# Two layer norms' reciprocal square roots: from a VectorE iteration to a GpSimd power

## Chip, cores and metric

One core of a Trainium2 chip. The metric is the device time of one execution in microseconds (us), as the median of several runs. A profiled execution of the same program gives the trace from which all rows below are taken.

## What is computed

One transformer block over x of 32 batches, 256 tokens, 128 features, all in 32-bit floats:

```python
m = mean(x); v = var(x)                       # over the 128 features
h = (x - m) / sqrt(v + 1e-5) * (1 + ca) + sa  # first layer norm, modulated
q, k, v = h @ Wq.T + bq, h @ Wk.T + bk, h @ Wv.T + bv      # 16 heads of 8
scores = where(|i - j| window of 128, q @ k.T, 0) * 8 ** -0.5
x = x + ga * (softmax(scores) @ v)
h = layernorm(x) * (1 + cb) + sb              # second layer norm, same form
gate = softmax(h @ w_gate.T); top 2 of 8 experts
x = x + gb * sum over the two experts of cw * (gelu(h @ W1 + b1) @ W2 + b2)
```

The reciprocal square root of v + 1e-5 is needed once per token and layer norm.

## The kernel before

Every engine has its own instruction list, written by hand; engines wait for each other on semaphores, and each engine works its list in order. There is no planner.

**Setup.** GpSimd clears big tiles (`k_diag` L579, `v_slot` L583), makes masks and identities, and ends with count POOL_SETUP of `s_pool0`. VectorE first computes a sigmoid (L742 to L744), then the terms of the first chunk's layer norm (`layer_terms(0)`), copies weights, splits the biases (L927 to L947), computes `layer_terms(1)` and packs the first chunk's keys and queries (`pack`, L799).

**Attention stage.** The work is cut in 16 chunks (T) of 2 batches, and 128 groups (G) of 4 heads: 4 groups per batch (B), 8 per chunk. Each engine runs a function `slot` once per group; s is the slot's number in its chunk, j that in its batch. 16 slots are one body; the first and the last body are written out, the six between are a loop, so that every second chunk from chunk 3 to 11 ends at the loop's branch. 15 more slots drain the pipeline. In slot G TensorE computes the scores of group G (4 heads, `pS1`, L1365 and L1368), adds the negated row maxima to the queries (L1413 and L1416, which wait for VectorE's `nshift` of group G-1), computes the shifted scores of group G-2 (`pS2`, L1377) and weighs the values of group G-3 (L1398, after GpSimd's masks). In most slots it also projects a piece of the next chunk's keys or queries (L1330, L1335), which ScalarE rounds (`rounded`, L1173) and VectorE packs. VectorE takes the row maximum of each of the four heads (`maxima(0)` to `maxima(3)`, L979), then writes `nshift` (L1040). Score bank h of 2 is free again when the maximum of two heads before is taken. ScalarE takes the exponentials (L1207). GpSimd copies `e_arg` (L632), masks the probabilities (L640, L642), scatters token rows to the experts by indirect DMA (L656) and does products of the attention output.

Between the maxima VectorE has small work. For the second layer norm of batch B-2: statistics and mean in the batch's slot j = 1, the first guess of the reciprocal square root ahead of `maxima(3)` in j = 2, three Newton steps (after `nshift` in j = 2, then ahead of `maxima(1)` and of `maxima(2)` in j = 3), and the offset (-mean times rstd) ahead of `maxima(3)` in j = 3. For the first layer norm of chunk T+2: statistics in slot s = 4, mean, guess and three Newton steps in s = 5, offset ahead of `maxima(1)` in s = 6. ScalarE applies both (L1181 at the end of s = 6, L1250 at the end of j = 3). A guess and its three Newton steps are 12 dependent instructions on 128x4 or 128x2 values, each waiting for the one before:

```python
dve.tensor_scalar(out.bitcast(I32), half.bitcast(I32), 1, None, ALU.logical_shift_right).then_inc(sem, 1)
dve.wait_ge(sem, done + 2)
dve.tensor_scalar(out.bitcast(I32), out.bitcast(I32), -1.0, float(0x5F3759DF - 2 ** 31), ALU.mult, ALU.add).then_inc(sem, 1)
```

**Experts.** From 950 us on the tokens, sorted by expert, go through the feed-forward in 72 steps; results are scattered and summed. Nothing of it is touched.

Of the kernel before, what the change touches and what calls it, by code (L numbers as in the profile page):

```python
# [5 lines left out]
P = 128  # L6
# [3 lines left out]
I32 = mybir.dt.int32  # L10
ALU = mybir.AluOpType
# [9 lines left out]
GB = H // HG  # L21
# [28 lines left out]
POOL_SETUP = 35  # L50
# [29 lines left out]


NEWTON = 3
RSTD_STEPS = 3 + 3 * NEWTON


def rsqrt_guess(dve, sem, done, out, var, half):


    dve.tensor_scalar(half, var, EPS, None, ALU.add).then_inc(sem, 1)
    dve.wait_ge(sem, done + 1)  # L90
    dve.tensor_scalar(out.bitcast(I32), half.bitcast(I32), 1, None, ALU.logical_shift_right).then_inc(sem, 1)
    dve.wait_ge(sem, done + 2)
    dve.tensor_scalar(out.bitcast(I32), out.bitcast(I32), -1.0, float(0x5F3759DF - 2 ** 31), ALU.mult, ALU.add).then_inc(sem, 1)


def rsqrt_newton(dve, sem, done, k, out, half, tmp):

    done = done + 3 + 3 * k
    dve.wait_ge(sem, done)
    dve.tensor_tensor(tmp, out, out, ALU.mult).then_inc(sem, 1)  # L100
    dve.wait_ge(sem, done + 1)
    dve.scalar_tensor_tensor(out=tmp, in0=tmp, scalar=0.5, in1=half, op0=ALU.mult, op1=ALU.mult).then_inc(sem, 1)
    dve.wait_ge(sem, done + 2)
    dve.scalar_tensor_tensor(out=out, in0=tmp, scalar=-1.5, in1=out, op0=ALU.add, op1=ALU.mult).then_inc(sem, 1)
# [15 lines left out]
def build(nc, x, wq, bq, wk, bk, wv, bv, w_gate, w1, b1, w2, b2, cond, wmod, out):  # L120
    with ExitStack() as ctx:
# [58 lines left out]
        half_var = sb("half_var", [P, NT])  # L180
        r_tmp = sb("r_tmp", [P, NT])
# [45 lines left out]
        half_var2 = sb("half_var2", [P, NBLK])  # L227
        r_tmp2 = sb("r_tmp2", [P, NBLK])
# [200 lines left out]
        def _(sp):  # L429
# [141 lines left out]
        def _(pool):  # L571
# [997 lines left out]
```

## Time and profile before

| | |
|---|---|
| median of 3 runs | 1290.58 us (1287.94 to 1296.56) |
| profiled execution | 1292.85 us |
| its span, first to last instruction | 1291.1 us |
| mean granted TensorE clock | 0.957 |
| attention, first scores to last `nshift` | 60.9 to 904.7 us |
| expert stage | from about 950 us |

Busy time counts what an engine executes, not its waits. A number in brackets behind a row of the timeline is the engine's idle time ahead of it and what ended that.
A row by stretch gives start:end, its length, then busy us (and instructions) of TensorE's matmuls (PE), its weight loads (PEld), VectorE (DVE), ScalarE (ACT) and GpSimd (POOL), the granted TensorE clock, the DMA engines' busy share and GB/s. A row of a group gives line, engine, operation, tiles, shapes and count, then busy us and mean ns of one, then the idle time ahead of it.

### The profile page before, as it was taken

The page shows a single profiled execution, that of the slowest core. Times are in us where ns is not written, and L with a number is a line of the kernel's source. Part 1 is how long each engine was busy: PE and PEld are TensorE (multiplying, and loading weights), DVE is VectorE, ACT ScalarE, POOL GpSimd, SP SyncE. Part 2 cuts the span into 40 slices and gives each one's busy share as a digit, 9 for nine tenths or more (in the row PEclk, how much of TensorE's full clock was granted, in tenths as well). Part 3 has the DMA queues.
Part 4 walks back from the last instruction along what each step waited for, and adds up shares of the span by engine and source line. Part 5 has one row for each costly group of instructions (what it writes and reads, how often), then busy time and mean ns, then how long its engine had stood idle before and what let it go on. Part 6 is the DMA issues. An engine that isn't in the chain of part 4 may idle for free. (4 is left out here: it accounts for less than half of the span.)

```text
span 1291.1 us, 38758 instructions
## 1 busy us (share of the span) xinstructions
PE 1134.5 (88%) x12098; PEld 888.0 (69%) x12098; DVE 914.1 (71%) x3054; ACT 714.3 (55%) x1779; POOL 673.3 (52%) x1015
## 2 busy tenths in 40 slices
PE   1599999989979989997997999999349999999977
PEld 0477777766767767776775777767238888888852
DVE  6677888968869886886987889878354555554525
ACT  1256766656656665665665666666324555555520
POOL 7013455546545564664555555566734555555530
PEclk9799999989989998998998999999769999999989
DMA  1337432313324132241423234221153222222238
GB/s 38 53 63 197 80 63 78 70 42 65 60 55 89 47 67 48 65 84 44 73 48 61 52 86 70 41 59 46 34 174 101 66 72 68 66 71 63 67 108 307
DMA packets 239652, 98.12 MB, mean 76 GB/s; under 512 B 142240, under 2 KB 227816, under 8 KB 239496
## 3 DMA queue, kind: packets, MB, share of 16 engines
q1 hardware_dynamic: 228488, 73.86, 27.2%
q0 software_dynamic: 8704, 17.97, 4.0%
q10 hardware_dynamic: 2304, 4.20, 0.8%
q8 instruction: 99, 1.62, 0.5%
q14 instruction: 57, 0.47, 0.1%
HBM read 47.50 MB, written 31.70 MB: 61 GB/s over the span
## 5 line engine op out<-in xcount | busy, mean ns | idle before, releaser
L640 POOL TENSOR_SCALAR_AFFINE_SELECT probs<-probs 128x512 f32<-128x512 f32 x128 | 81.5, 637 | 313.6 <-ACT probs L1207 313.6
L718 POOL DMA_INDIRECT y_token<-y_out,dest x144 | 157.5, 1093 | 140.4 <-issue 79.0
L979 DVE TENSOR_REDUCE row_max<-pS1b 128x2 f32<-128x512 f32 x256 | 174.4, 681 | 58.7 <-PE pS1b L1368 56.4
L979 DVE TENSOR_REDUCE row_max<-pS1a 128x2 f32<-128x512 f32 x256 | 175.3, 685 | 48.2 <-PE pS1a L1368 44.8
L1207 ACT ACTIVATE probs<-pS2b 128x512 f32<-128x512 f32 x256 | 154.2, 602 | 81.8 <-PE pS2b L1377 81.5
L1365 PE MATMUL pS1a<-k_diag,q_pack 128*128 128x256 f32 x512 | 129.6, 333 | 40.4 <-issue 27.6
L1207 ACT ACTIVATE probs<-pS2a 128x512 f32<-128x512 f32 x256 | 154.4, 603 | 2.6 <-PE pS2a L1377 1.8
L1530 PEld LDWEIGHTS pO<-w_ring,hidT 128*128 128x128 f32 x1152 | 135.8, 192 | 20.0 <-issue 19.2
L656 POOL DMA_INDIRECT x_expert<-h_rows,row_i x128 | 130.1, 1017 | 34.8 <-issue 34.5
L1530 PE MATMUL pO<-w_ring,hidT 128*128 128x128 f32 x1152 | 145.0, 279 | 2.7 <-DVE y_sum L1141 2.1
L1398 PE MATMUL pO<-probs,v_slot 128*32 128x256 f32 x2048 | 136.9, 385 | 0.0
L1377 PE MATMUL pS2b<-q_shift,k_diag 128*128 128x256 f32 x512 | 125.4, 326 | 1.0 <-ACT probs L1207 0.8
L1365 PEld LDWEIGHTS pS1a<-k_diag,q_pack 128*128 128x128 f32 x512 | 79.1, 195 | 67.8 <-issue 38.0
L1377 PE MATMUL pS2a<-q_shift,k_diag 128*128 128x256 f32 x512 | 122.4, 321 | 0.0
L1281 ACT ACTIVATE y_out<-y_sum,row_gate 128x128 f32<-128x128 f32 x144 | 50.0, 394 | 124.8 <-DVE y_sum L1141 124.8
L1365 PE MATMUL pS1b<-k_diag,q_pack 128*128 128x256 f32 x512 | 117.0, 310 | 1.3 <-DVE row_max L979 1.3
L1212 ACT ACTIVATE q_shift<-pB 128x256 fp32r<-128x256 f32 x128 | 49.2, 385 | 120.1 <-PE pB L1416 118.8
L1365 PEld LDWEIGHTS pS1b<-k_diag,q_pack 128*128 128x128 f32 x512 | 79.3, 192 | 42.2 <-issue 36.7
L1108 DVE COPY w_ring<-experts 128x1156 f32 x72 | 55.3, 768 | 51.0 <-PE pO L1530 42.7
L1377 PEld LDWEIGHTS pS2b<-q_shift,k_diag 128*128 128x128 f32 x512 | 80.2, 197 | 1.8 <-ACT probs L1207 1.8
L642 POOL TENSOR_SCALAR_AFFINE_SELECT probs<-probs 128x512 f32<-128x512 f32 x128 | 81.4, 636 | 0.0
L1398 PEld LDWEIGHTS pO<-probs,v_slot 128*32 128x32 f32 x2048 | 56.0, 109 | 36.5 <-issue 2.9
(235 smaller groups left out, 2644.4 us busy)
## 6 DMA issues: line engine op xcount, KB each, us to landing
k_diag<-k_pack SPq DMA_DIRECT2D x64, 256.0 KB
xs<-x_expert SPq DMA_DIRECT2D x72, 130.0 KB, 2.3
fin_y<-y_token SPq DMA_DIRECT2D x16, 512.0 KB, 5.9
x_in<-in_L_attn_x_dram SPq DMA_DIRECT2D x16, 256.0 KB, 3.3
v_rows<-xn SPq DMA_DIRECT2D x16, 256.0 KB, 2.3
v_slot<-v_rows SPq DMA_DIRECT2D x32, 128.0 KB, 6.6
x_res<-in_L_attn_x_dram SPq DMA_DIRECT2D x32, 128.0 KB
experts<-in_L_ffn_W_dram SPq DMA_DIRECT2D x16, 256.0 KB, 4.7
```

Of the source, the lines that this page charges most:

```text
L640: pool.affine_select(out=pr[:, :, P:2 * P], in_=pr[:, :, P:2 * P], compare_op=ALU.is_ge, fill=0.0, base=0, pattern=[[0, HG], [-1, P]], cha ...
L642: pool.affine_select(out=pr[:, :, 2 * P:3 * P], in_=pr[:, :, 2 * P:3 * P], compare_op=ALU.is_ge, fill=0.0, base=-1, pattern=[[0, HG], [1, P]],
L656: pool.indirect_dma_start(x_expert[:, :], bass.IndirectOffsetOnAxis(ap=row_i[:, b, k, e:e + 1], axis=0), h2_rows[:, b, e, k, :], None).the ...
L718: pool.indirect_dma_start(y_token[:, :], bass.IndirectOffsetOnAxis(ap=dest[:, (u - 1) % SU, k:k + 1], axis=0), y_out[:, (u - 1) % 2, k, :] ...
L979: dve.tensor_reduce(row_max[:, g % 2, h, :], pS1[h % 2][:, :].rearrange("p (k j) -> p k j", k=NBLK), AX_X, ALU.max).then_inc(s_red, 1)
L1108: dve.tensor_copy(w_ring[:, r, :], experts[:, bass.ds(e, 1), :].rearrange("p o n -> p (o n)")).then_inc(s_w, 1)
L1207: act.activation(probs[:, g % 2, h, :], pS2[h % 2][:, :], ACT.Exp).then_inc(s_exp, 1)
L1281: act.activation(y_out[:, q, k, :], y_sum[:, q, k, :], ACT.Copy, scale=row_gate[:, (u - 1) % SU, k:k + 1]).then_inc(s_yout, 1)
L1365: pe.matmul(pS1[h % 2][:, k * S:(k + 1) * S], q_pack[:, par, s, k * P:(k + 1) * P], k_diag[:, par, s, h, :], start=(k == 0), stop=False, s ...
L1377: last = pe.matmul(pS2[h % 2][:, k * S:(k + 1) * S], k_diag[:, g2 // CG, g2 % CG, h, k * P:(k + 1) * P], q_shift[:, g % 2, :], start=True, ...
L1398: last = pe.matmul(pO[SLOT * h:SLOT * h + SLOT, 0:S], v_slot[:, g3 // CG, k, g3 % CG, h, :], probs[:, (g - 3) % 2, h, k * S:(k + 1) * S], ...
L1530: last = pe.matmul(pO[:, k * E:(k + 1) * E], hidT[:, q, c, k * P:(k + 1) * P], w, start=(c == 0), stop=(c == HC - 1))
```

## The change

Both guesses and all Newton steps leave VectorE. GpSimd adds the epsilon and raises to the power -0.5 by one `tensor_tensor` against a tile of -0.5, which a new clear fills (so all counts of `s_pool0` move by one). The first chunk's power stands ahead of GpSimd's big clears, the second chunk's ahead of the clear of `nshift`. In the slots the power of chunk T+2 follows the masks in s = 5 and that of batch B-2 follows them in j = 2, each ahead of the scatters. VectorE keeps the statistics, the mean and the offset; the chunk's offset moves in s = 6 from ahead of `maxima(1)` to behind `maxima(2)`.

```diff
-POOL_SETUP = 35
+POOL_SETUP = 36
+POOL_POWER = 5
-def rsqrt_guess(dve, sem, done, out, var, half):
-def rsqrt_newton(dve, sem, done, k, out, half, tmp):
...
@@ gpsimd, setup
+            pool.memset(minus_half[:, :], -0.5).then_inc(s_pool0, 1)
+            pool.wait_ge(s_pool0, POOL_POWER)
+
+            def layer_power(t):
+                apart(pool, s_aggr, NT * (t + 1))
+                apart(pool, s_xn, NT * t)
+                apart(pool, s_off, t)
+                pool.tensor_scalar(var_eps[:, :], mean_var[:, :, 1], EPS, None, ALU.add).then_inc(s_rstd, 1)
+                apart(pool, s_rstd, 2 * t + 1)
+                pool.tensor_tensor(rstd[:, :], var_eps[:, :], minus_half[:, :], ALU.pow).then_inc(s_rstd, 1)
+
+            def batch_power(B):
+                apart(pool, s_aggr2, NBLK * (B + 1))
+                apart(pool, s_n2, NBLK * B)
+                pool.tensor_scalar(var_eps2[:, :], mean_var2[:, :, 1], EPS, None, ALU.add).then_inc(s_rstd2, 1)
+                apart(pool, s_rstd2, 2 * B + 1)
+                pool.tensor_tensor(rstd2[:, :], var_eps2[:, :], minus_half[:, 0:NBLK], ALU.pow).then_inc(s_rstd2, 1)
+            layer_power(0)
             pool.memset(bias_lhs[:, :, :, :], 0.0).then_inc(s_pool0, 1)
             pool.memset(k_diag[:, :, :, :, :].bitcast(F32).rearrange("p a g h i -> p (a g h i)"), 0.0).then_inc(s_pool0, 1)
...
+            layer_power(1)
             pool.memset(nshift[:, :, :, :, :].bitcast(F32).rearrange("p b k h s -> p (b k h s)"), 0.0).then_inc(s_pool0, 1)
...
@@ gpsimd, slot, behind the masks
+                if s == 5 and live(T + 2, CHUNKS):
+                    layer_power(T + 2)
+                if g % GB == 2 and live(GB * it + g // GB - 2, NB):
+                    batch_power(GB * it + g // GB - 2)
...
@@ vector, slot
-                if j == 3 and live(B - 2, NB):
-                    batch_newton(B - 2, 1)
...
-                if s == 6 and live(T + 2, CHUNKS):
-                    layer_offset(T + 2)
                 if live(G, GROUPS):
                     maxima(1)
...
-                    batch_newton(B - 2, 2)
-                    layer_guess(T + 2)
                 if live(G, GROUPS):
                     maxima(2)
...
-                if j == 2 and live(B - 2, NB):
-                    batch_guess(B - 2)
+                if s == 6 and live(T + 2, CHUNKS):
+                    layer_offset(T + 2)
...
-                    layer_newton(T + 2, 0)
-                    batch_newton(B - 2, 0)
-                    layer_newton(T + 2, 1)
-                    layer_newton(T + 2, 2)
```

## Rows read from the trace of the kernel before

**Rows 1.** The page, part 1: busy time of each engine
```profile
PE 1134.5 (88%) x12098; PEld 888.0 (69%) x12098; DVE 914.1 (71%) x3054; ACT 714.3 (55%) x1779; POOL 673.3 (52%) x1015
```

**Rows 2.** Busy time by stretch: slots 3, 6, 7 and the sum of chunk 8's slots
```profile
506.63:514.07 7.44, 7.44 (x120) 5.86 (x118) 6.85 (x25) 4.98 (x12) 3.50 (x6) 1.00 0.36 39
...
525.75:533.42 7.67, 6.56 (x81) 4.76 (x80) 7.26 (x30) 5.08 (x13) 4.70 (x7) 1.00 0.53 118
533.42:540.07 6.65, 5.52 (x51) 4.13 (x51) 5.89 (x24) 4.71 (x11) 3.36 (x7) 1.00 0.08 24
...
sum 51.92, PE 49.68 PEld 38.13 DVE 44.38 ACT 34.62 POOL 30.72; mean PE 6.21 PEld 4.77 DVE 5.55 ACT 4.33 POOL 3.84
```

**Rows 3.** List of waits, 100 to 950 us: total us, times, longest
```profile
POOL probs L640 <- ACT probs L1207: 295.0, 121, 8.8
...
PE pS1a L1365 <- issue: 27.6, 10, 3.3
...
PE pB L1413 <- DVE nshift L1040: 23.0, 29, 1.2
```

**Rows 4.** Timeline of TensorE and VectorE, 519 to 540 us (start, us)
```profile
519.64 0.28 PE L1368 MATMUL pS1a<-neg,identb 128*128 128x256 bf16 x1
519.68 0.36 PE L1413 MATMUL pB<-q_pack,ident_r 128*128 128x256 f32 x1
...
532.07 0.28 PE L1368 MATMUL pS1a<-neg,identb 128*128 128x256 bf16 x1
...
532.48 0.68 DVE L979 TENSOR_REDUCE row_max<-pS1b 128x2 f32<-128x512 f32 x1
...
533.42 0.39 PE L1413 MATMUL pB<-q_pack,ident_r 128*128 128x256 f32 x1 [1.06 <-DVE nshift L1040]
...
539.24 0.28 PE L1368 MATMUL pS1a<-neg,identb 128*128 128x256 bf16 x1
```

**Rows 5.** VectorE's groups by line: busy us, mean ns, idle before
```profile
L100 DVE TENSOR_TENSOR r_tmp<-rstd 128x2 f32<-128x2 f32 (+1 forms) x144 | 32.1, 223 | 0.8
...
L102 DVE SCALAR_TENSOR_TENSOR r_tmp<-r_tmp,half_var 128x2 f32<-128x2 f32 (+1 forms) x144 | 24.4, 170 | 5.0
L104 DVE SCALAR_TENSOR_TENSOR rstd<-r_tmp,rstd 128x2 f32<-128x2 f32 (+1 forms) x144 | 23.8, 165 | 5.0
...
L93 DVE TENSOR_SCALAR rstd<-rstd 128x2 int32<-128x2 int32 (+1 forms) x48 | 13.2, 275 | 1.6
L91 DVE TENSOR_SCALAR rstd<-half_var 128x2 int32<-128x2 int32 (+1 forms) x48 | 12.8, 267 | 1.7
...
L89 DVE TENSOR_SCALAR half_var<-mean_var 128x2 f32<-128x2 f32 (+1 forms) x48 | 12.0, 250 | 0.1
```

**Rows 6.** GpSimd's groups by line, and one row of its timeline
```profile
L632 POOL TENSOR_SCALAR e_arg<-nshift 128x8 f32<-128x8 f32 x128 | 32.3, 252 | 49.9 <-DVE nshift L1040 46.8 <-issue 1.4
...
L671 POOL TENSOR_TENSOR o_rows<-o_rows,o_tmp 128x288 f32<-128x288 f32 x32 | 25.7, 803 | 7.3 <-POOL o_tmp L666 6.7
...
L687 POOL TENSOR_SCALAR token_id<-token_id 128x4 f32<-128x4 f32 x32 | 7.4, 230 | 4.6 <-POOL h_rows L685 3.9
...
513.28 0.64 POOL L640 TENSOR_SCALAR_AFFINE_SELECT probs<-probs 128x512 f32<-128x512 f32 x1 [3.44 <-ACT probs L1207]
```

**Rows 7.** Timeline of the setup: GpSimd, VectorE, TensorE
```profile
16.82 3.51 POOL L583 MEMSET v_slot<- 128x4096 f32 x1
...
7.93 12.48 DVE L742 TENSOR_SCALAR c_exp<-c_exp 128x128 f32<-128x128 f32 x1 [7.81 <-ACT c_exp L1161]
...
22.70 0.38 DVE L758 BATCH_NORM_AGGREGATE mean_var<-stats 128x2 f32<-128x6 f32 x4
...
33.58 0.16 DVE L927 TENSOR_SCALAR bias_row<-bias_row 12x32 f32<-12x32 f32 x1
...
60.93 0.76 PE L1365 MATMUL pS1a<-k_diag,q_pack 128*128 128x256 f32 x2 [7.78 <-DMA k_diag<-k_pack]
```

**Rows 8.** Timeline of the drain: GpSimd, VectorE
```profile
918.63 0.97 POOL L656 DMA_INDIRECT x_expert<-h_rows,row_i  x1 [3.54 <-issue]
...
918.14 0.16 DVE L825 SCALAR_TENSOR_TENSOR mean_off<-mean_var,rstd 128x2 f32<-128x2 f32 x1
```

More of the change, by code:

```diff
@@ L79, in over_groups @@
         slot(BODIES, g)
-NEWTON = 3
-RSTD_STEPS = 3 + 3 * NEWTON
-def rsqrt_guess(dve, sem, done, out, var, half):
[L89 to L93, printed above, removed]
-def rsqrt_newton(dve, sem, done, k, out, half, tmp):
[L98 to L104, printed above, removed]
 def over_steps(eng, step):
@@ L179, in build @@
         rstd = sb("rstd", [P, NT])
-        half_var = sb("half_var", [P, NT])
-        r_tmp = sb("r_tmp", [P, NT])
+        var_eps = sb("var_eps", [P, NT])
+        minus_half = sb("minus_half", [P, NT])
         mean_off = sb("mean_off", [P, NT])
@@ L758, in layer_mean @@
                     dve.bn_aggr(mean_var[:, a, :], stats[:, a, :]).then_inc(s_aggr, 1)
-            def layer_guess(t):
-                dve.wait_ge(s_aggr, NT * (t + 1))
-                after(dve, s_xn, NT * t)
-                rsqrt_guess(dve, s_rstd, RSTD_STEPS * t, rstd[:, :], mean_var[:, :, 1], half_var[:, :])
-            def layer_newton(t, k):
-                rsqrt_newton(dve, s_rstd, RSTD_STEPS * t, k, rstd[:, :], half_var[:, :], r_tmp[:, :])
             def layer_offset(t):
-                dve.wait_ge(s_rstd, RSTD_STEPS * (t + 1))
+                dve.wait_ge(s_rstd, 2 * (t + 1))
                 dve.scalar_tensor_tensor(out=mean_off[:, :], in0=mean_var[:, :, 0], scalar=-1.0, in1=rstd[:, :],
@@ L775, in layer_terms @@
                 layer_mean(t)
-                layer_guess(t)
-                for k in range(NEWTON):
-                    layer_newton(t, k)
                 layer_offset(t)
@@ L1010, in slot @@
                     gate_sums(B - 3)
-                if j == 3 and live(B - 2, NB):
-                    batch_newton(B - 2, 2)
-                if s == 5 and live(T + 2, CHUNKS):
-                    layer_guess(T + 2)
                 if live(G, GROUPS):
@@ L1027, in slot @@
                     batch_stats(B - 2, b)
-                if s == 5 and live(T + 2, CHUNKS):
-                    layer_newton(T + 2, 0)
                 if j == 0 and live(B - 2, NB):
@@ L1048, in slot @@
                     batch_mean(B - 2)
-                if j == 2 and live(B - 2, NB):
-                    batch_newton(B - 2, 0)
                 if s == 4 and live(T + 2, CHUNKS):
                     layer_stats(T + 2, par, it + 1)
-                if s == 5 and live(T + 2, CHUNKS):
-                    layer_newton(T + 2, 1)
-                    layer_newton(T + 2, 2)
             over_groups(dve, slot)
```

25 lines of the change are left out of this document (9 added, 16 removed).

## Prediction

> **What bounds the kernel now.** I read the page's busy line first: TensorE 88%, VectorE 71%, GpSimd 52% of the span [rows 1]. That is an average over three stages; the change touches the setup (to 61 us), the attention stage (61 to 905 us) and its drain (to 940 us), and nothing of the expert stage. So the question is who waits for VectorE in the attention stage. That stage repeats exactly: one chunk is 8 slots, and I cut the chunk at the starts of TensorE's matmul of L1413, one per slot. In slot 3 TensorE is busy all of its 7.44 us, so what VectorE does there is free. In slots 6 and 7 it is busy 6.56 of 7.67 and 5.52 of 6.65 us: these are the only holes, and they are all of the 2.24 us by which the chunk's 51.92 us exceed the 49.68 busy [rows 2]. Their owner is in the list of waits: L1413 waits for `nshift` (VectorE, L1040) 29 times for 23.0 us, while GpSimd's long waits are for ScalarE, so GpSimd has time [rows 3]. The timeline shows the mechanism. When VectorE keeps pace, L1413 follows the last score matmul by 0.04 us (519.64 to 519.68). At slot 6's end it follows by 1.35 us (532.07 to 533.42), since VectorE reached its fourth maximum only at 532.48, having just finished the three `guess` steps; at slot 7's end it is 0.83 us (539.24 to 540.07); the starts of L1413 are the edges of the stretches [rows 2, 4].
>
> Ends of matmuls are modelled, so some waiting hides inside "busy". I therefore also compared each start-to-start distance with the shortest for the same pair of lines. Per chunk this gives lateness owed to VectorE of 0.26 in slot 5, 0.29 + 1.31 in slot 6 and about 0.38 + 0.45 + 0.79 in slot 7: 3.5 us. The pattern stands in chunks 2, 4, 6, 8, 10, 12 and nearly in 1, 13, 14. In the chunks 3, 5, 7, 9, 11, which end at the loop's branch, slot 7's end is taken by TensorE's own 5 to 6 us of "issue" (27.6 us in 10 waits [rows 3]), and only the first 1.9 us are VectorE's.
>
> **Part 1: what leaves VectorE.** 12 instructions for each of 16 chunks and 32 batches, 576 in all, six lines of 32.1 + 24.4 + 23.8 + 13.2 + 12.8 + 12.0 = 118.3 us busy and some 14 us of gaps among them [rows 5]. Per chunk that is 36 instructions, some 7 us of the 44.38 us that VectorE is busy [rows 2]. Only those ahead of a late maximum count. Slots 1 to 4 are bound by TensorE: gain nothing there, hidden by its own work. In slots 5 to 7 VectorE runs without a gap, and loses there the layer's guess and three Newton steps (0.8 + 0.5 + 1.4 us) and the batch's (1.2 + 0.5 + 0.6 + 0.5): 5.5 us against 3.5 us of lateness. So the lateness mostly goes, and the next thing late is a chain, not a sum: the projection piece that ScalarE rounds, then VectorE packs (1.1 us), then three small operations, two maxima (0.6 each) and `nshift` (0.17). Laying slot 7 out anew from L1413's start, the pack begins at 2.65 us (ScalarE's rounding keeps its distance), the fourth maximum at 4.7, `nshift` is there at 5.6, where TensorE alone would be ready at 5.0: 0.6 us stay. For slot 6 the same gives 6.25 against 6.06: 0.2 stay. Gain: 3.5 - 0.8 = 2.7 us in each of 6 full chunks, 2.0 to 2.4 in chunks 1, 13 and 14, 1.7 in each of the 5 before a branch: 16.2 + 6.6 + 8.5 = 31 us. Bounds: 20 (only the holes of the windows, less the 0.8, and 1.0 in the chunks at a branch) and 40 (nothing stays). In the last chunk (867 to 905 us, no projections) the guess and Newton steps stand ahead of `nshift` in four slots: 2.5 us (1 to 4).
>
> **Part 2: what GpSimd gets.** Two instructions per power, 48 powers. The addition costs 0.25 us, as `e_arg` does (252 ns), with a dependent pair's 0.3 us gap behind it. The power itself no row shows. Below it lies a 128x4 operation at 0.23 us; above it I take the dearest ordinary one, 128x288 at 0.80 us, and I allow that a power is software of many steps per element: 0.2 to 3 us, and I take 0.8, nearer the small shapes since a partition has only 2 or 4 elements [rows 6]. With the waits ahead of it a power occupies the queue some 1.5 us. Behind it stand the scatters L656 and the masks L640/L642 of the next slot. GpSimd idles 3.44 us ahead of slot 3's mask [rows 6], and 2.3 and 2.9 us in the two like rows of slots 6 and 7; three powers per chunk add 4.5 us to 30.72 busy of 51.92 [rows 2]. So they are covered; uncovered they would cost 1.5 us each, 72 us. Would VectorE wait for the result? The batch's power can start when the mask of slot 2 ends, 0.4 us into slot 3; its offset comes after the third maximum of slot 3, some 4 us later. The layer's has the second half of slot 5 and all of slot 6 up to its third maximum, to which its offset moves; ScalarE needs `xn`'s offset only at that slot's end. Powers up to about 3 us cost nothing; edits of counts and tile names are nothing either.
>
> **Part 3: the setup, where both engines are ordered anew.** GpSimd's first power now stands ahead of the big clears and waits for VectorE's statistics; behind it are the clears of `k_diag` and `v_slot`, 18 us of GpSimd's time from 2.6 us on. Before, VectorE's first addition was started at 7.93 us and took 12.48 us, to 20.41: it ended just after the `v_slot` clear, where GpSimd first paused [rows 7]. So that addition was shut out by GpSimd's clears. Now GpSimd is idle then: addition, reciprocal, product, statistics (2.7 us, up to the end of L758 at 23.08 [rows 7]) end at about 10.8, the first power at 12, and the clears run 12 to 30.5 instead of 1.7 to 20.4. VectorE is 13 us ahead and meets them later: at 19.7 it reaches L927, again an SBUF-to-SBUF `tensor_scalar` (0.16 us at 33.58 when nothing stood against it [rows 7]). If this one is shut out too, it ends at 30.5 and the setup gains 3 us; if not, the second power, behind all of GpSimd's clears and small setup work (reached at 24.9 before, at 35 now), holds `layer_offset(1)` and the packs queued behind it until 36, where they stood at 41.7, and the gain is 5.7 us. I take 3, range -4 to 6. POOL_SETUP is reached at 39 instead of 26, ahead of the 60.93 at which the first scores start [rows 7].
>
> The Trainium skill, "SBUF — State Buffer", section "Who interferes with whom", says that copies, casts and `tensor_scalar` of VectorE may take the port pair shared with GpSimd and that who issues first keeps the other out for the whole instruction; by that rule, with which the 12.48 us agree, L927 is shut out and the 3 us stand, against 5.7 without it.
>
> **Part 4: the drain.** The last two batches' 12 steps stand bare on VectorE (915.5 to 918.1, 930.2 to 933.0), and a scatter of GpSimd followed the one before after 3.54 us instead of 0.3 [rows 8], just when that row of small operations ended. But batch powers queue behind two scatters of 1.0 us. I count 2 us (-1 to 4).
>
> **Sum.** 31 + 2.5 + 3 + 2 = 38.5 us. The profiled execution took 1292.85 us (span 1291.1), so 1254.3; the median of the runs, 1290.58, lies 2.3 us lower: 1252. I forecast 1253 us.
>
> **Rivals.** (a) A power costs more than its cover. From 3 us VectorE waits for offsets; from about 5 us GpSimd itself is the bound, since (51.92 - 30.72 - some 4 us of gaps) / 3 = 5.7, less 0.6 for the addition and its gap. At 6 us a chunk becomes 30.7 + 4 + 3 x 6.6 = 54.5 us, the gain is gone and 2.6 x 16 = 42 us are lost: 1333 us. At 4 to 5 us it comes out near 1285, the same. For it: no row prices a power. Against: 2 or 4 elements per partition. (b) VectorE's time was not the bound: the lateness reappears because another chain ends there (ScalarE's rounding and exponentials, busy 5.08 and 4.71 us in slots 6 and 7 [rows 2]), so that only half of the 31 us comes: 1268 us. For it: ScalarE has the normalising of four blocks at slot 6's end. Against: it idles 2.6 us of slot 6's 7.67. (c) The first power pays once for fetching code. GpSimd's queue and VectorE stand some 6 us longer at 11 us, the clears end at 36.5, L927 with them, and the setup loses 3 us instead of gaining 3: 1259 us, inside the range. The Trainium skill, "GPSIMD Engine Reference", section "Instruction dispatch", has about 6 us for the first call of a freshly loaded kernel; no row of this trace shows such a call. (d) The change doesn't shorten VectorE's list: it still has as many instructions, or the power is emitted as several: 1291 us.
>
> **Chances.** Forecast (1242 to 1264) 0.64, with (c) in it at 0.1; (b) or another half gain (1264 to 1277) 0.17; (a) mild or (d), within 1%, 0.08; (a) dear, slower, 0.07; more than forecast, 0.04. 1% is 13 us, about what a measurement of this kernel can tell. The range goes to 1240 and 1275: it holds the bounds 20 and 40 of part 1 together with -4 and 6 of part 3. Faster 0.85, same 0.08, slower 0.07.
>
> **What would show it.** Per power: one instruction of 128x2 or 128x4 on GpSimd of under 3 us. Slots 6 and 7 of a full chunk: 6.2 and 5.6 us instead of 7.67 and 6.65, slot 3 unchanged at 7.44. Setup: L742 well under 1 us, L927 of over 5 us, first scores at 57 to 58 instead of 60.9. Wrong would be: VectorE idle ahead of L770 or L825 for `rstd`, masks L640 waiting for nobody, or holes of slot 7 as long as before with ScalarE named.

## The result, and the profile after

The kernel after takes 1276.14 us (median of 4 runs, 1272.59 to 1277.89) against 1289.54 us for the kernel before beside it: 13.4 us faster. The ratio over the runs side by side is 0.9879, 95% interval 0.9841 to 0.9916 (the two medians alone give 0.9896). The forecast was 1253 us with a range of 1240 to 1275: the sign is right, the size is about a third of what was forecast, and the time lies just outside the range.

The profiled execution took 1272.59 us (span 1270.8), 20.3 us of span less than the one before (1291.1). That is more than the medians say: the profiled execution of before lies 3.3 us over the median of its runs here, the one of after 3.6 us under its own. The expert stage, which no edit touches, ranges from 338.1 to 346.9 us among the profiled executions of this study. So I take stages, not totals, from traces, and above all the slots of the attention stage, which repeat within 0.1 us from one full chunk to the next.

The page of the kernel after, part 1, against [rows 1]:

```profile
PE 1106.7 (87%) x11975; PEld 889.9 (70%) x12098; DVE 823.1 (65%) x2478; ACT 710.8 (56%) x1779; POOL 722.3 (57%) x1112
```

(123 of TensorE's matmul records are missing from this trace, its 12098 weight loads are all there; so I compare its distances, not its busy time.) VectorE has exactly 576 instructions and 91 us less, GpSimd 97 more (48 additions, 48 powers, the constant) and 49 us more. GpSimd's groups by line (busy us, mean ns, idle before):

```profile
L569 POOL TENSOR_TENSOR rstd<-var_eps,minus_half 128x2 f32<-128x2 f32 x32 | 23.1, 722 | 4.2
L562 POOL TENSOR_TENSOR rstd<-var_eps,minus_half 128x4 f32<-128x4 f32 x16 | 16.7, 1046 | 2.1
L567 POOL TENSOR_SCALAR var_eps<-mean_var 128x2 f32<-128x2 f32 x32 | 7.3, 228 | 0.1
```

A power costs 0.72 us for 128x2 and 1.05 us for 128x4 (0.8 was taken, 0.2 to 3 allowed). The doubled width costs 0.32 us more.

The busy time by stretch, same columns as [rows 2]: slots 6 and 7 of chunk 8, and the chunk's sum (the eight distances have the medians 5.83, 7.15, 7.44, 5.60, 6.07, 6.77, 5.92, 5.52 us over six full chunks, together 50.30):

```profile
513.51:520.28 6.77, 6.13 (x80) 4.73 (x80) 5.53 (x20) 4.18 (x10) 5.46 (x9) 1.00 0.60 133
520.28:526.20 5.92, 5.24 (x50) 4.15 (x51) 4.77 (x15) 5.39 (x15) 4.46 (x7) 1.00 0.09 27
...
sum 50.36, PE 47.92 PEld 38.24 DVE 38.90 ACT 34.39 POOL 34.03; mean PE 5.99 PEld 4.78 DVE 4.86 ACT 4.30 POOL 4.25
```

Slot 3 is still 7.44 us, as forecast. Slot 6 went from 7.67 to 6.77 (6.25 forecast), slot 7 from 6.65 to 5.92 (5.6 forecast): the chunk gained 1.62 us, not 2.7. The wait that was to go is smaller, not gone; the list of waits, 100 to 950 us, against [rows 3]:

```profile
PE pB L1377 <- DVE nshift L1009: 14.9, 28, 1.1
```

L1377 is the old L1413. It still waits for `nshift` 28 times, for 14.9 us instead of 23.0. The timeline of chunk 8 shows why; GpSimd (POOL), VectorE (DVE) and TensorE, in order of time within each engine (start, us):

```profile
518.76 0.64 POOL L634 TENSOR_SCALAR_AFFINE_SELECT probs<-probs 128x512 f32<-128x512 f32 x1 [0.53 <-ACT probs L1171]
...
525.41 0.63 POOL L636 TENSOR_SCALAR_AFFINE_SELECT probs<-probs 128x512 f32<-128x512 f32 x1
...
518.83 0.58 DVE L760 SCALAR_TENSOR_TENSOR mean_off<-mean_var,rstd 128x4 f32<-128x4 f32 x1
519.34 0.68 DVE L958 TENSOR_REDUCE row_max<-pS1b 128x2 f32<-128x512 f32 x1
520.05 0.17 DVE L1009 SCALAR_TENSOR_TENSOR nshift<-row_max,nfloor 128x8 fp32r<-128x8 f32 x1
...
525.67 0.39 DVE L1009 SCALAR_TENSOR_TENSOR nshift<-row_max,nfloor 128x8 fp32r<-128x8 f32 x1
...
520.28 0.39 PE L1377 MATMUL pB<-q_pack,ident_r 128*128 128x256 f32 x1 [0.48 <-DVE nshift L1009]
...
526.20 0.38 PE L1377 MATMUL pB<-q_pack,ident_r 128*128 128x256 f32 x1 [0.68 <-DVE nshift L1009]
```

Read the ends. The offset of slot 6 (L760) takes 0.58 us where the shortest of its kind takes 0.15, and ends at 519.41, with the mask L634 (519.40). `nshift` of slot 7 takes 0.39 instead of 0.17 and ends at 526.06, with the mask L636 (526.04). It is so in nearly every chunk: 13 of the 14 offsets are stretched and end with L634; of the 17 `nshift` of the kernel that take 0.3 us or more, 15 end with L636. Both operations stand directly ahead of what L1377 waits for. The excesses, 0.43 and 0.22 us, are three quarters of the 0.84 us by which the two slots exceed the forecast.

The setup did what part 3 said (VectorE, GpSimd and TensorE, against [rows 7]):

```profile
7.81 0.23 DVE L740 TENSOR_SCALAR c_exp<-c_exp 128x128 f32<-128x128 f32 x1 [7.68 <-ACT c_exp L1125]
...
20.82 10.02 DVE L906 TENSOR_SCALAR bias_row<-bias_row 12x32 f32<-12x32 f32 x1
...
11.16 1.05 POOL L562 TENSOR_TENSOR rstd<-var_eps,minus_half 128x4 f32<-128x4 f32 x1
...
27.30 3.50 POOL L576 MEMSET v_slot<- 128x4096 f32 x1
...
58.04 0.77 PE L1329 MATMUL pS1a<-k_diag,q_pack 128*128 128x256 f32 x2 [7.87 <-DMA k_diag<-k_pack]
```

The addition that took 12.48 us takes 0.23; L906 (the old L927) is shut out in its place, 10.02 us for 12x32 elements, and ends at 30.84 with the clear of `v_slot` (30.80). The first power takes 1.05 us like all others. The first scores start at 58.04 instead of 60.93, the first `nshift` 2.65 us earlier than before.

The drain got longer: from the last `nshift` to the end of the expert table 44.35 us before, 47.33 after. GpSimd there, against [rows 8]:

```profile
891.92 1.09 POOL L654 DMA_INDIRECT x_expert<-h_rows,row_i  x1 [0.17 <-issue]
896.39 0.97 POOL L654 DMA_INDIRECT x_expert<-h_rows,row_i  x1 [3.38 <-issue]
897.40 0.25 POOL L567 TENSOR_SCALAR var_eps<-mean_var 128x2 f32<-128x2 f32 x1
897.73 0.72 POOL L569 TENSOR_TENSOR rstd<-var_eps,minus_half 128x2 f32<-128x2 f32 x1
898.65 1.07 POOL L654 DMA_INDIRECT x_expert<-h_rows,row_i  x1 [0.20 <-issue]
```

The second scatter still waits 3.38 us, though VectorE has no row of small operations any more: it stood idle from 894.3 to 898.49 waiting for `rstd`. The power is behind that wait and ahead of the next scatter.

### The profile page after: what moved, and what is told of

Same layout as the page of the kernel before. It is cut to its first block, busy times and chain, and to the rows that moved or that the text cites. A ratio compares the mean times of both kernels' runs of the same rounds, so it can differ in the third digit from the quotient of the medians.

```text
span 1270.8 us, 37851 instructions
## 1 busy us (share of the span) xinstructions
PE 1106.7 (87%) x11975; PEld 889.9 (70%) x12098; DVE 823.1 (65%) x2478; ACT 710.8 (56%) x1779; POOL 722.3 (57%) x1112
## 3 DMA queue, kind: packets, MB, share of 16 engines
q8 instruction: 99, 1.62, 0.5%
## 4 chain that ended last, share of the span: by engine, by line
PE 51%; issue 16%; DVE 9%; DMA 9%; POOL 7%; ACT 3%; DVEq 1%; SPq 1%; POOLq 1%; ACTq 0%
PE pO L1362 6%; DMA y_token<-y_out,dest 6%; PE pPa L1299 5%; PE pS1a L1329 5%; PE pS1b L1329 5%; PE pS2a L1341 4%; PE pS2b L1341 4%; PE pPb L1299 4%; DVE row_max L958 2%; PE pO L1494 2%; PE pS1b L1332 2%; PE pB L1422 2%; PE pS1a L1332 2%; DMA fin_y<-y_token 2%; POOL x_expert L654 2%
## 5 line engine op out<-in xcount | busy, mean ns | idle before, releaser
L716 POOL DMA_INDIRECT y_token<-y_out,dest x144 | 154.0, 1070 | 144.7 <-issue 76.5
L634 POOL TENSOR_SCALAR_AFFINE_SELECT probs<-probs 128x512 f32<-128x512 f32 x128 | 81.3, 635 | 227.8 <-ACT probs L1171 227.8
L786 DVE SCALAR_TENSOR_TENSOR q_pack<-rounded,low_mask,pPb 128x512 fp32r<-128x512 f32 x64 | 70.6, 1103 | 24.9 <-ACT rounded L1137 24.8
```

What stands on the lines that cost most here:

```text
L634: pool.affine_select(out=pr[:, :, P:2 * P], in_=pr[:, :, P:2 * P], compare_op=ALU.is_ge, fill=0.0, base=0, pattern=[[0, HG], [-1, P]], cha ...
L716: pool.indirect_dma_start(y_token[:, :], bass.IndirectOffsetOnAxis(ap=dest[:, (u - 1) % SU, k:k + 1], axis=0), y_out[:, (u - 1) % 2, k, :] ...
L786: dve.scalar_tensor_tensor(out=dst, in0=rounded[:, n, :, :].bitcast(F32), scalar=low_mask[:, n:n + 1], in1=pP[n][:, :].rearrange("p (c n) ...
```

## The experiments

The kernels ran in three groups, each on one chip beside the kernel before, to which its ratios belong (they are taken over the runs side by side, so they differ a little from the quotient of the medians): again to setup by Newton (before: 1289.22 us), batches only to short masks (1290.18), joined and combine ahead (1290.65). Slots are medians of the full chunks that end at no branch; "stage" is from the first to the last `nshift`, "drain" as above.

| kernel | median us | ratio, interval | first scores | slot 6 | slot 7 | chunk | stage | drain |
|---|---|---|---|---|---|---|---|---|
| before | 1289.54 | | 60.93 | 7.67 | 6.64 | 51.92 | 838.84 | 44.35 |
| after | 1276.14 | 0.9879, 0.9841 to 0.9916 | 58.04 | 6.77 | 5.92 | 50.30 | 817.97 | 47.33 |
| again | 1275.95 | 0.9881, 0.9851 to 0.9911 | 57.08 | 6.77 | 5.92 | 50.30 | 819.38 | 47.62 |
| offset early | 1269.25 | 0.9841, 0.9820 to 0.9862 | 56.87 | 6.56 | 5.92 | 50.10 | 815.90 | 47.43 |
| power first in drain | 1274.14 | 0.9882, 0.9855 to 0.9910 | 57.87 | 6.77 | 5.93 | 50.30 | 817.49 | 48.13 |
| setup by Newton | 1277.64 | 0.9919, 0.9897 to 0.9940 | 59.39 | 6.79 | 5.91 | 50.30 | 819.13 | 47.43 |
| batches only | 1277.00 | 0.9895, 0.9856 to 0.9934 | 59.26 | 6.87 | 5.91 | 50.41 | 820.08 | 47.49 |
| layers only | 1288.55 | 0.9994, 0.9974 to 1.0015 | 56.97 | 7.73 | 6.32 | 51.67 | 835.79 | 44.30 |
| three powers | 1278.41 | 0.9918, 0.9891 to 0.9945 | 62.05 | 6.71 | 5.71 | 49.99 | 820.30 | 50.94 |
| short masks | 1260.58 | 0.9776, 0.9731 to 0.9822 | 57.43 | 6.29 | 5.92 | 49.82 | 811.08 | 46.05 |
| joined | 1266.47 | 0.9810, 0.9782 to 0.9837 | 57.68 | 6.56 | 5.92 | 50.12 | 813.81 | 46.22 |
| combine ahead | 1271.56 | 0.9858, 0.9831 to 0.9885 | 57.84 | 6.56 | 6.10 | 50.23 | 814.01 | 46.44 |

**Again.** The kernel after without an edit.

> The changed kernel once more, beside the three variants. The profiled executions gave a gain of 20 us (span 1291.1 to 1270.8), the medians 13 us (1289.5 to 1276.1). If the profile stands for all executions, the ratio comes out near 0.985 and full chunks again at 50.2 to 50.4 us with slots 6 and 7 at 6.77 and 5.92 us. If the executions outside the profile lose something that it doesn't show, the ratio stays at 0.989 or above.

The same slots to 0.01 us and the drain within 0.3 us; the gain of 13.3 us stands. The executions behind such a median differ by as much as some of the effects below: five of the six took 1274.73 to 1276.54 us, one 1264.92. So the slots carry the argument, and the medians only support it.

**The offset early.** In slot 6 the layer's offset stands ahead of the second maximum instead of the fourth.

```diff
                 if live(G, GROUPS):
                     maxima(1)
+                if s == 6 and live(T + 2, CHUNKS):
+                    layer_offset(T + 2)
...
-                if s == 6 and live(T + 2, CHUNKS):
-                    layer_offset(T + 2)
```

> The chunk's offset moves in slot 6 from ahead of maxima(3) to ahead of the pack that follows maxima(1). Theory A (the offset on the path to nshift, stretched to 0.58 us by GpSimd's mask, is what slot 6 kept of its lateness): the offset takes 0.16 to 0.2 us, slot 6 falls from 6.77 to about 6.25 us, each of 14 chunks gains 0.5 us, the whole 7 us. Rival B (ScalarE's rounding or exponentials hold slot 6): slot 6 stays at 6.7 or more and the time doesn't move. Rival C (the mask then meets nshift instead of the offset): slot 6 at 6.5 to 6.6, gain 3 us.

Slot 6 fell by 0.21 us only, to the 6.56 of rival C. VectorE, GpSimd and TensorE at its end:

```profile
515.19 0.15 DVE L760 SCALAR_TENSOR_TENSOR mean_off<-mean_var,rstd 128x4 f32<-128x4 f32 x1
...
518.63 0.47 DVE L1009 SCALAR_TENSOR_TENSOR nshift<-row_max,nfloor 128x8 fp32r<-128x8 f32 x1
...
518.45 0.63 POOL L636 TENSOR_SCALAR_AFFINE_SELECT probs<-probs 128x512 f32<-128x512 f32 x1
...
519.16 0.39 PE L1377 MATMUL pB<-q_pack,ident_r 128*128 128x256 f32 x1 [0.27 <-DVE nshift L1009]
```

The offset takes 0.15 us there. But `nshift`, now earlier, meets the second mask and waits it out: 0.47 us, ending at 519.10 with L636 (519.08). The stretch moved on to the next operation; 0.30 of the 0.43 us came back. The median fell by 6.7 us, more than the 3 of rival C; see the open points.

**The power first in the drain.** In the last body the batch's power is issued one slot earlier, ahead of the first scatter.

```diff
-                if g % GB == 2 and live(GB * it + g // GB - 2, NB):
+                drain = isinstance(it, int) and it == BODIES
+                if g % GB == (1 if drain else 2) and live(GB * it + g // GB - 2, NB):
```

> Only in the drain, the power of the last two batches goes ahead of the scatters of slot j = 1 instead of behind them. Theory A (the drain grew by 3 us, 44.4 to 47.3 from the last nshift to the expert table, since the power queues behind a scatter that is held for 3.4 us): VectorE's wait of 4.1 us ahead of the offset goes, and the drain falls by 3 to 4 us to about 43.5. Rival B (the scatters are on the path themselves, so that they just come later by the power's 1.3 us): the drain stays within 1 us of 47.3.

No gain: 48.13 us, as rival B has it. The power ran at 891.38, the first scatter at 892.33 and the second at 896.64, 4.3 us after the first, as it was 4.5 in the kernel after and 4.6 before. So that wait follows the first scatter, whatever VectorE or the power do, and the power ahead of both merely pushed both.

**The setup by Newton.** The two reciprocal square roots of the setup go back to VectorE, so no power stands among GpSimd's clears; the loop keeps its powers.

```diff
-            layer_power(0)
...
-            layer_power(1)
...
                 layer_mean(t)
+                rsqrt_guess(dve, s_newt, RSTD_STEPS * t, rstd[:, :], mean_var[:, :, 1], half_var[:, :])
+                for k in range(NEWTON):
+                    rsqrt_newton(dve, s_newt, RSTD_STEPS * t, k, rstd[:, :], half_var[:, :], r_tmp[:, :])
                 layer_offset(t)
```

> The powers of chunks 0 and 1 are undone: VectorE's guess and Newton steps in the setup, no power ahead of GpSimd's clears; all powers of the slots stay. Theory A (the setup gains only since VectorE's first addition no longer runs against the clears): L742's addition takes 12.5 us again, the first scores start at 60.9 instead of 58.0, the first nshift comes 2.7 us later and the rest of the kernel is as changed: 2.7 us slower than the changed kernel. Rival B (the gain of the setup is that of 24 steps less): L742 short, first scores near 60.9 less 9.

VectorE and GpSimd of this kernel:

```profile
7.51 9.08 DVE L766 TENSOR_SCALAR c_exp<-c_exp 128x128 f32<-128x128 f32 x1 [7.38 <-ACT c_exp L1159]
...
19.25 1.34 DVE L90 TENSOR_SCALAR half_var<-mean_var 128x4 f32<-128x4 f32 x1
...
2.75 13.76 POOL L599 MEMSET k_diag<- 128x16384 f32 x1
...
17.06 3.51 POOL L603 MEMSET v_slot<- 128x4096 f32 x1
```

The first addition is shut out again, but only to the end of the first clear (16.59 against 16.51); in the kernel before it was kept out through the second too. The next `tensor_scalar` then waited for the second clear (20.59 against 20.57). The first scores started at 59.39, not at the 60.9 that I expected: later than in every kernel with single powers in the setup (56.87 to 58.04) and 1.5 us earlier than in the kernel before. Batches only, which has the setup of before, gives 59.26, and there too the addition ended with the first clear (9.22 us). So the start varies by 1.7 us for the same order, by whether the addition gets in between the two clears, and the setup's gain is 1.2 to 4.1 us rather than a firm 2.65. The run is 1.7 us slower than again.

**Batches only, layers only.** The kernel before with only the batch's, or only the layer's reciprocal square roots as powers.

```diff
+                if g % GB == 2 and live(GB * it + g // GB - 2, NB):
+                    batch_power(GB * it + g // GB - 2)
-                    batch_guess(B - 2)
-                    batch_newton(B - 2, 0)
-                    batch_newton(B - 2, 1)
-                    batch_newton(B - 2, 2)
```

```diff
+                if s == 5 and live(T + 2, CHUNKS):
+                    layer_power(T + 2)
-                    layer_guess(T + 2)
-                    layer_newton(T + 2, 0)
-                    layer_newton(T + 2, 1)
-                    layer_newton(T + 2, 2)
```

> Only the batch's reciprocal square roots (128x2) are powers on GpSimd; the layer's 12 steps stay on VectorE, and the setup is that of the kernel before. My theory: what counts is what stands directly ahead of the late matmul of L1413, not how much VectorE does. The batch's guess stands ahead of slot 6's fourth maximum, and its Newton steps are in slot 7, while the layer's steps lie earlier. So the chunk should be 50.1 to 50.6 us (50.30 with both, 51.92 before), with slot 7 at 5.9; first scores at about 61 as before, drain near 47 to 48, the run 1275 to 1279 us. Rival: the gain goes with VectorE's busy time, of which the batch's steps are about two thirds: a chunk near 50.9 us, slot 7 at 6.1 to 6.2, 1281 us.

> Only the layer's reciprocal square roots (128x4) are powers on GpSimd, those of the setup too; the batch's 12 steps stay on VectorE. My theory: the steps that count are the batch's, so the chunk stays at 51.3 to 51.9 us, with slot 7 at 6.6; first scores at 57 to 58, drain as before at 44 to 45: the run at 1282 to 1286 us, of which 3 us from the setup. Rival (gain goes with busy time, the layer's third): chunk 51.4, slot 6 shorter by 0.5, and 1280 us. Read from slots 6 and 7: by the first the layer's steps give under 0.3 us in either.

The batch's powers give 1.51 of the chunk's 1.62 us, the layer's 0.25 (slot 7 takes 0.3 of it, against my bound; in two of the six full chunks it takes nothing, 6.72 us). The layer's steps were a third of the work and lay far ahead of the late matmul. Layers only as a whole is no faster than before (0.9994; I had expected 1282 to 1286 us, theory and rival alike), though its profiled execution, the fastest of its ten at 1283.18 us, has a stage 3 us shorter and scores 4 us earlier. Its VectorE at the end of slot 6 shows what the guess's time is made of:

```profile
525.98 0.61 DVE L89 TENSOR_SCALAR half_var<-mean_var 128x2 f32<-128x2 f32 x1
526.63 0.56 DVE L91 TENSOR_SCALAR rstd<-half_var 128x2 int32<-128x2 int32 x1
527.22 0.17 DVE L93 TENSOR_SCALAR rstd<-rstd 128x2 int32<-128x2 int32 x1
```

Three equal operations take 0.61, 0.56 and 0.17 us: 14 of 32 of the first end with mask L653, 14 of 32 of the second with L655. About 0.8 us of the 1.3 us "cost" of the guess is time in which the masks hold it.

**Three powers.** Each power is computed three times, twice into a spare tile.

```diff
+                for n in range(2):
+                    pool.tensor_tensor(spare[:, n, :], var_eps[:, :], minus_half[:, :], ALU.pow).then_inc(s_more, 1)
                 pool.tensor_tensor(rstd[:, :], var_eps[:, :], minus_half[:, :], ALU.pow).then_inc(s_rstd, 1)
```

> Each power is computed three times, twice into a spare tile, so 2.1 us more of GpSimd for a layer and 1.44 us for a batch, 5.0 us more per chunk; nothing else changes. My theory: GpSimd's idle time (2.1 us ahead of slot 5's mask, 0.5 ahead of slot 6's, 0.9 ahead of slot 7's) and the slack behind the masks cover it: the chunk stays within 0.4 us of 50.30, the drain is 2.5 to 3.5 us longer, the setup 2 to 4 us, the run 4 to 10 us above that of the kernel after. Rival: the powers are what now ends last, so the gain missing is theirs: each chunk longer by 1.6 + 0.6 us or more (masks late one for one), the run 35 us or more above it.

4.9 us more of GpSimd per chunk, and the chunk is 0.31 us shorter; the run is 2.3 us over the kernel after, less than I expected. Slot 7 explains it (VectorE, GpSimd):

```profile
529.83 0.17 DVE L1015 SCALAR_TENSOR_TENSOR nshift<-row_max,nfloor 128x8 fp32r<-128x8 f32 x1
...
529.59 0.97 POOL L660 DMA_INDIRECT x_expert<-h_rows,row_i  x1 [0.30 <-issue]
...
530.81 0.66 POOL L640 TENSOR_SCALAR_AFFINE_SELECT probs<-probs 128x512 f32<-128x512 f32 x1
```

The masks came later than `nshift`, which now stood beside a scatter and took 0.17 us: slot 7 is 5.71 us instead of 5.92, just about the 0.22 us less. The further powers cost 4 us in the setup and 3.6 in the drain, where nothing covers them.

**Short masks.** On top of the offset early, GpSimd's masks cover 8 of each 128 columns; the rest of the triangular masking of the probabilities is left out.

```diff
-                    pool.affine_select(out=pr[:, :, P:2 * P], in_=pr[:, :, P:2 * P], compare_op=ALU.is_ge, fill=0.0,
-                                       base=0, pattern=[[0, HG], [-1, P]], channel_multiplier=1).then_inc(s_aff, 1)
+                    pool.affine_select(out=pr[:, :, P:P + 8], in_=pr[:, :, P:P + 8], compare_op=ALU.is_ge, fill=0.0,
+                                       base=0, pattern=[[0, HG], [-1, 8]], channel_multiplier=1).then_inc(s_aff, 1)
```

> The offset ahead of the second maximum as in the earlier run with it there, and GpSimd's two masks per slot cover only 8 of 128 columns each, so they take some 0.1 to 0.2 us instead of 0.64; the rest of the triangular masking of the probabilities is left out. My theory: slots 6 and 7 are still long because the last VectorE operation ahead of L1377 (the offset or nshift) is shut out of SBUF by a mask of GpSimd. Then nshift takes 0.17 us in both, slot 6 falls from 6.56 to 6.25 to 6.3 and slot 7 from 5.92 to 5.65 to 5.7, the chunk to 49.5 to 49.7, and stretched VectorE operations that end with a mask are gone. Rival: another chain (ScalarE's rounding or TensorE) ends there anyway: slots 6 and 7 stay at 6.5 to 6.6 and 5.9 with the wait turned to another engine.

Slot 6 fell to 6.29 us, as the theory asked (6.25 by the forecast). Slot 7 did not move. GpSimd's next operation, L664, had moved up to where the masks were; slot 7 of chunk 8, and of chunk 13, where it started 0.2 us later against `nshift` (VectorE, then GpSimd):

```profile
520.74 0.39 DVE L1009 SCALAR_TENSOR_TENSOR nshift<-row_max,nfloor 128x8 fp32r<-128x8 f32 x1
...
784.83 0.20 DVE L1009 SCALAR_TENSOR_TENSOR nshift<-row_max,nfloor 128x8 fp32r<-128x8 f32 x1
...
520.28 0.82 POOL L664 TENSOR_TENSOR o_tmp<-o_mask,e_shift 128x144 f32<-128x144 f32 x2
...
784.56 0.82 POOL L664 TENSOR_TENSOR o_tmp<-o_mask,e_shift 128x144 f32<-128x144 f32 x2 [0.16 <-issue]
```

L664 is two operations in a row. In chunk 8 `nshift` meets the second and ends with it (521.13 against 521.10), and the slot takes 5.92 us. In chunk 13 it starts 0.27 us behind L664 instead of 0.46, near the end of the first of the two, and takes 0.20; the slot takes 5.63 us, where the kernel after has 5.84 in this chunk. So slot 7 gives back these 0.2 us once `nshift` isn't held, and about 0.1 us over the forecast stays in a full chunk (5.71 with three powers).

This run also shows what the power itself does to VectorE. At the end of slot 6 `nshift` now starts just behind a power (VectorE, then GpSimd):

```profile
515.10 0.21 DVE L1009 SCALAR_TENSOR_TENSOR nshift<-row_max,nfloor 128x8 fp32r<-128x8 f32 x1
...
515.09 0.72 POOL L569 TENSOR_TENSOR rstd<-var_eps,minus_half 128x2 f32<-128x2 f32 x1
```

It is not held: beside 14 such powers of 0.72 us `nshift` took 0.17 to 0.21 us.

**Joined.** The offset early; the layer's statistics moved from slot 4's end to behind the third maximum of slot 5; and the drain's power between the first and the second scatter.

```diff
-                if s == 4 and live(T + 2, CHUNKS):
-                    layer_stats(T + 2, par, it + 1)
+                if s == 5 and live(T + 2, CHUNKS):
+                    layer_stats(T + 2, par, it + 1)
...
                         pool.indirect_dma_start(x_expert[:, :], bass.IndirectOffsetOnAxis(ap=row_i[:, b, k, e:e + 1], axis=0),
                                                 h2_rows[:, b, e, k, :], None).then_inc(s_sc, 16)
+                        if isinstance(it, int) and it == BODIES and g % GB == 1 and e == 0 and live(B + 2, NB):
+                            batch_power(B + 2)
```

> Three edits of places in the kernel after: the layer's offset ahead of slot 6's second maximum; the layer's statistics out of slot 4's end (where 0.85 us of them delay the first maximum of slot 5) to behind the third maximum of slot 5, their mean behind that slot's nshift; and in the drain the batch's power between the first and the second scatter, in the 3.4 us for which the second waits. My theory: slot 5 falls from 6.07 to 5.8 to 5.9 us, slot 6 stays at 6.56 and slot 7 at 5.92, so the chunk is 49.8 to 49.9; the drain falls from 47.4 to 46.2 to 46.8 us, if that wait isn't one that begins only with the scatter ahead of it; the run at 1263 to 1267 us. Rival: the statistics' move pushes the layer's power on GpSimd later and the masks of slot 6 with it, and slot 6 loses what slot 5 gains: chunk 50.1. Rival for the drain: the wait follows whatever stands ahead, and the drain stays at 47.4.

The drain fell to 46.22 us. GpSimd there:

```profile
887.36 1.09 POOL L654 DMA_INDIRECT x_expert<-h_rows,row_i  x1 [0.17 <-issue]
888.49 0.25 POOL L567 TENSOR_SCALAR var_eps<-mean_var 128x2 f32<-128x2 f32 x1
888.82 0.72 POOL L569 TENSOR_TENSOR rstd<-var_eps,minus_half 128x2 f32<-128x2 f32 x1
891.79 1.06 POOL L654 DMA_INDIRECT x_expert<-h_rows,row_i  x1 [2.25 <-issue]
```

The second scatter starts 4.43 us after the first, as without the power: the wait covered it. Slot 5 stayed at 6.06 us, against my 5.8 to 5.9. The statistics did hold something: in chunk 8's slot 5 the scores of the third head start 1.79 us into the slot in the kernel after and 1.61 here. But TensorE then waits for ScalarE's copy `h2T` (ScalarE, then TensorE's weight load):

```profile
507.08 0.38 ACT L1189 COPY h2T<-pO 128x256 f32<-128x256 f32 x1
...
507.67 0.62 PEld L1364 LDWEIGHTS pO<-probs,v_slot 128*32 128x32 f32 x16 [0.34 <-issue]
```

The weighing of the values (L1364) waits in this slot for `h2T`, for the masks and for the copy `oT`; the last two were done at 505.75 and 505.20, `h2T` at 507.46, and in all six full chunks the weight load starts 0.21 us behind it. Two chains ended at nearly the same time, and moving the one left the other. With 1266.47 us this is the fastest of the kernels that leave nothing out, 1.9% under the kernel before; its interval overlaps those of offset early and of combine ahead.

**Combine ahead.** The joined kernel with `o_tmp` and `o_rows` of GpSimd ahead of the masks in every fourth slot, to delay the masks as the further powers had.

```diff
+                if g % GB == 3 and live(GB * it + g // GB - 1, NB):
...
+                    for k in range(NBLK):
...
+                    pool.tensor_tensor(rows, rows, o_tmp[:, :, :, :].rearrange("p k h v -> p (k h v)"),
+                                       ALU.add).then_inc(s_f2, 1)
                 if live(G - 2, GROUPS):
                     apart(pool, s_exp, HG * (G - 1))
```

> The joined kernel, and in every fourth slot GpSimd's combining of the batch (o_tmp and o_rows, 0.83 + 0.80 us) stands ahead of the masks instead of behind them, so that slot 7's masks start about 0.7 to 0.9 us later, as they did with three powers. My theory (a GpSimd operation issued first holds SBUF's shared port pair against nshift): the masks now start after nshift, nshift takes 0.17 to 0.2 us instead of 0.39, slot 7 falls from 5.92 to 5.65 to 5.75 us and the chunk to 49.6; the run 2 to 3 us under the joined kernel. Rival: the two-input additions of GpSimd ahead of the masks hold nshift or the offset as the masks did: slot 7 stays at 5.9 or becomes longer, with the stretched operation ending with o_rows.

The rival came true, and my theory missed. The masks were late enough (524.49), but (VectorE, GpSimd):

```profile
523.95 0.61 DVE L1011 SCALAR_TENSOR_TENSOR nshift<-row_max,nfloor 128x8 fp32r<-128x8 f32 x1
...
523.74 0.79 POOL L643 TENSOR_TENSOR o_rows<-o_rows,o_tmp 128x288 f32<-128x288 f32 x1 [0.28 <-POOL o_tmp L638]
524.49 0.64 POOL L649 TENSOR_SCALAR_AFFINE_SELECT probs<-probs 128x512 f32<-128x512 f32 x1
```

`nshift` waits out `o_rows` (both end at 524.53 to 524.56). Slot 7 is 6.10 us, and the run 5 us slower than the joined one.

## Why the prediction was wrong, by its own steps

**What bounds the kernel: right.** The holes of slots 6 and 7 were VectorE's and slot 3 didn't move. By the profiled executions the kernel is 20.3 us faster and its attention stage 20.9 us shorter.

**Part 1: the residue was mis-sized.** This is the step that failed. It laid the slots out anew with each remaining operation at its short duration (0.17 for `nshift`, 0.15 for the offset) and let 0.2 and 0.6 us stay, 0.8 in all. What stayed is 1.9: slot 6 0.52 more, slot 7 0.32 more, and the 0.26 of slot 5, which were charged to VectorE alone. Slot 5 stayed at 6.05 to 6.08 us in every kernel: VectorE's statistics of the layer hold it, and when they are moved ScalarE's copy `h2T` does. Of the 0.52 and 0.32, GpSimd's masks are 0.43 and 0.22, shown by the ends of the operations, by short masks (slot 6 at 6.29) and by three powers and chunk 13 of short masks (slot 7 at 5.71, and 5.63 for 5.84). The 0.2 us that are left of the two have no owner here. So all of part 1 but the last chunk brought 19.3 us instead of 31. That is under its lower bound of 20, which by its own terms is only 18: nine chunks at 2.24 - 0.8, and five at 1.0. The trace had it already. [rows 5] give the guess's lines 250 to 275 ns in the mean, and the timeline of the kernel before has them at the end of slot 6 (VectorE, GpSimd):

```profile
531.30 0.16 DVE L89 TENSOR_SCALAR half_var<-mean_var 128x2 f32<-128x2 f32 x1
531.49 0.49 DVE L91 TENSOR_SCALAR rstd<-half_var 128x2 int32<-128x2 int32 x1
532.02 0.55 DVE L93 TENSOR_SCALAR rstd<-rstd 128x2 int32<-128x2 int32 x1
...
531.92 0.63 POOL L642 TENSOR_SCALAR_AFFINE_SELECT probs<-probs 128x512 f32<-128x512 f32 x1
```

The third ends at 532.57 with the mask's 532.55; alone each takes 0.16 to 0.17. I booked all 1.2 us as work that leaves. The work left, the masks stayed, and whoever stands in that place next waits for them: that is a wait in the place of the one removed, and it was no rival of the list. An operation that is held costs nothing where nobody waits for it: in the kernel before, `nshift` of slot 5 already took 0.39 us (525.23), ending with mask L640, and L1413 was not later for it; in the kernel after it takes 0.17 there, and the slot is as long. Of the rivals, (b) or another half gain (1264 to 1277 us) holds the median at its far end, but (b)'s owner, ScalarE, shows in slot 5 alone; in slots 6 and 7 it was the masks.

The Trainium skill, "SBUF — State Buffer", section "Who interferes with whom", was used for the setup alone. The same section says that a VectorE operation with two inputs in SBUF contends with a GpSimd operation that reads SBUF, whichever starts first; `nshift` and the offset are such operations and the masks read `probs`. The traces agree: 0.17 becomes 0.39 us, 0.15 becomes 0.58. For the power they don't: it reads SBUF too, and `nshift` beside it took 0.17 to 0.21 us. There the measurement decides.

| term | forecast, us | profiled execution |
|---|---|---|
| 6 full chunks | 16.2 | 9.7 |
| chunks 1, 13, 14 | 6.6 | 4.0 |
| 5 chunks at a branch | 8.5 | 5.6 |
| chunk 0 | none | 0.2 |
| last chunk | 2.5 | 1.6 |
| setup | 3 | 2.65 |
| drain | 2 | -3.0 |
| experts | none | -0.2 |
| sum | 38.5 (38.8 by these terms) | 20.5 (span: 20.3) |

Of the 18.2 us between forecast and profiled gain, part 1 and the last chunk are 12.7 and the drain is 5.0. The five chunks at a branch are the least sure row: by the profiled execution of again they gain 4.7, not 5.6, as the branch itself varies by up to 1 us from chunk to chunk.

**Part 2: right.** Powers of 0.72 and 1.05 us are covered in the loop, and so are three of each (rival (a) is far off). Rival (d) is out by the instruction counts; (c) by the first power's 1.05 us.

**Part 3: right in mechanism**, with L906 shut out and ending at 30.84 (30.5 forecast). The 2.65 us gained agree with the 3 of the forecast partly by luck: batches only and the setup by Newton show that the start of the scores varies by 1.7 us for the same order.

**Part 4: the sign was wrong.** The 3.54 us gap between two scatters was read as waiting for VectorE's small operations, because both ended at the same time. After the change it is 3.38 us with VectorE idle. It follows the first scatter, whatever stands around it. The power came behind it: 18.3 us passed from the last `nshift` to the combination `o_rows` before (923.07), 20.7 after (901.91). Of the 2.4 us, 1.1 are the power between scatters (3.53 us from the second scatter to `o_tmp` before, 4.62 after); 1.4 are no loss but an earlier mark: the last `nshift` gained more than the masks behind it (their end 9.1 us behind it before, 10.5 after). The last batch lost 0.6 us more, since GpSimd's L680 now waits for the scatters.

**From span to median.** The terms give 20.3 us, the medians 13.4. The remaining 7 us are the place of the two profiled executions among their runs (3.3 above, 3.6 below); the forecast took 2.3 us off for the first. The profiled execution of again, 1276.44 us and near its median, is 3.9 us longer in span than that of the kernel after: 3.1 us in the expert stage, which no edit touches, 1.4 from first to last `nshift` and 0.3 in the drain, with the first `nshift` 1.0 earlier. The slots are the same.

**Open.** What the 3.4 us between the first and second scatter of the drain are (only that neither VectorE nor a power makes them), and why executions of one kernel differ by several microseconds in the expert stage. The second bears on the 6.7 us that offset early gains in the median over again: of the 6.5 us between their profiled executions 3.5 are in the attention stage and 2.7 in the expert stage, which its edit doesn't touch.

## What to carry to other kernels

An operation's duration in a crowded stretch isn't its price: compare it with the shortest of its kind, and look which instruction of another engine ends when it ends. If the excess is another engine's, removing the operation hands the wait to its successor; count only the short duration as gain, and lay the successor against the other engine's intervals. A gap that ends when something else ends has no owner until one of the two has been moved.

## What the runs showed of the hardware

- GpSimd's power of 128x2 takes 0.68 to 0.73 us and of 128x4 1.00 to 1.05, the first call like the rest.
- Small VectorE operations whose operands all lie in SBUF (`scalar_tensor_tensor`, `tensor_scalar`, casts) are kept out by a GpSimd mask, multiplication or addition that was issued first, and end with it: 0.17 us becomes up to 0.61 beside a mask. GpSimd's power is the exception: besides the 14 `nshift` of short masks, `place_of` took its 0.16 to 0.17 us inside a power in the drain of the kernel after (909.90, power from 909.67). The setup's `tensor_scalar` operations are kept out by clears, up to 12.48 us. In the kernel after, `bn_stats`, `bn_aggr`, `reciprocal` and an addition that reads PSUM are not longer beside masks (28 `bn_stats` at 0.26 to 0.29 us each, 14 of the additions at 0.69). Beside a scatter `nshift` took its 0.17 us (529.83 with three powers).
- Whether VectorE gets in between two GpSimd instructions varies: two clears kept an addition out for 12.48 us in the kernel before, and in the setup by Newton it ended at 16.59, after the first of them.
